# Two direct tiles fewer in the second edge phase of a graph network, with offsets in partitions of their own

## The chip, the cores and the metric

One core of a Trainium2 chip runs the whole program. The metric is device microseconds of one execution; times are given as the median of the runs, and the profile is of one further execution, with its own time beside it.

## What is computed

Two graph layers run one after the other over 6250 nodes with 96 features and 106250 edges that are sorted by destination (`src`, `dst`, and 32 attributes for each edge). Cut to what matters:

```
h = relu(layernorm(x))
edge_input = concat(h[src], edge_attr)
messages = gelu(edge_input @ mW1 + mb1) @ mW2 + mb2
gates = sigmoid(gelu(edge_input @ gW1 + gb1) @ gW2 + gb2)
aggregated = segment_sum(messages * gates, dst)
x = x + layernorm(h + update(h, aggregated))

h = relu(layernorm(x))
h_mean = segment_sum(h[src], dst) / max(degree, 1)
h_max = segment_max(relu(h @ W_pool + b_pool)[src], dst)
x = x + leaky_relu(batchnorm(h @ W_self1 + h_mean @ W_neigh1) + batchnorm(h @ W_self2 + h_max @ W_neigh2))
```

Each layer thus fetches a row of a node table for every edge, by the edge's source.

## The kernel before

Each engine has its own instruction stream, and semaphores tie them together. The stages follow each other: a preparation of the nodes that fills `table0` (192 floats a node) in DRAM; the first edge phase; an update of the nodes that fills `table1` (193 floats a node); the second edge phase; the output.

**Tiles and groups.** An edge phase walks over 208 groups (`NG`) of four tiles of 128 edges. A tile is normally fetched by one indirect DMA that POOL issues (`gather0` at L642, `gather1` at L691): 128 rows of the table land in one of four ring slots of `rows`. POOL may refill a slot only when PE has used the group that lies there (`rows_added`, `rows_summed`).

**Direct tiles.** 33 groups of each phase have their fourth tile fetched in another way, by single-row DMAs: SP issues 64 of its rows and ACT the other 64 (`fetch_direct`, L401), into one of two `direct_rows` buffers. The list `DIRECT` holds these groups, about one in six (8, 14, 20, ... 204). The rows of one tile are spread evenly over the groups of the walk between one direct group and the next, two groups ahead (`LEAD`). The byte offset of each row comes out of a register, and every 24 rows an instruction loads the registers from `direct_src` (L397). `direct_src` holds the offsets of three tiles and is filled by a small DMA a tile from `direct_offsets` (`load_sources`, L458). `direct_offsets` is made once at the start: SP loads the 33 x 128 node numbers (L430), and POOL multiplies them by the row's bytes of either table (L614), ahead of the first step of the preparation (L624, L629). The last group has one more tile of ten rows, the tail, which SP fetches alone (L494).

**The second edge phase.** For each group, PE turns the four tiles (L1042), DVE scans them along the edges for running maxima with a mask that says where a destination begins (L1320), PE turns the result back (L1050), ACT keeps the ends (L835), PE picks them into windows (L1030) and sums the rows (L1062), and DVE adds the windows up (L1307, L1313). The masks come by DMA from `same_dst`, one for two groups (`load_masks`, L533), into two halves of `stream`; a half is loaded when an older scan is done.

**What sets the order around the change.** SP's stream of the second phase is written out by `load1`, group by group: now and then a load of indices (L450), one `load_sources` a direct tile, a mask at every second group, and between these its share of the direct rows. ACT's stream has its share of the direct rows ahead of and behind its activations of a group. POOL's stream has nothing but gathers. There is no planner: the lists and the loops set the order.

```
DIRECT = [LEAD + (NG - 4 - LEAD) * (n + 1) // N_DIRECT for n in range(N_DIRECT)]

def tiles_gathered(at):
    return GROUP - (2 if at == NG - 1 else 1 if at in DIRECT else 0)
```

Of the kernel before, what the change touches and what calls it, by code (L numbers as in the profile page):

```python
# [29 lines left out]
P = 128  # L30
# [55 lines left out]

def tiles_gathered(at):


    return GROUP - (2 if at == NG - 1 else 1 if at in DIRECT else 0)  # L90


def landed(at):


    return 16 * sum(tiles_gathered(g) for g in range(at % RING, at + 1, RING))


def direct_in_work(at):


    n = next((n for n, group in enumerate(DIRECT) if at < group - LEAD), None)
    if n is None:
        return None
    first = DIRECT[n - 1] - LEAD if n else 0
    return n, at - first, DIRECT[n] - LEAD - first

# [28 lines left out]
def gnn(nc, x, src_lanes, src_direct, src_tail, dst_lanes, dst_next_lanes, dst_ext, edge_attr_t,  # L136
        mW1, mb1, mW2, mb2, gW1, gb1, gW2, gb2, uW1, ub1, uW2, ub2, ln_g, ln_b,
        W_self1, W_neigh1, W_pool, b_pool, W_self2, W_neigh2, g1, beta1, g2, beta2, out):
    with ExitStack() as ctx:
# [235 lines left out]
        def fetch_direct(engine, kind, step, phase, rows, first, landing, part=None):  # L375


            at = step.item()[0]
            work = direct_in_work(at)
            if work is None:  # L380
# [8 lines left out]
            for i in range(low, high):  # L389
                if i % PER_LOAD == 0:  # L390
                    if i == 0:
                        wait(engine, direct_loaded[phase][n % 3], 16 * (n // 3 + 1))
                        if n >= 2:
                            wait(engine, (rows_added, rows_summed)[phase], DIRECT[n - 2] + 1)
                        hold(engine, sp_passed if engine is nc.sync else act_passed)
                    count = min(PER_LOAD, rows - i)
                    nodes[kind] = nc.values_load_multi_w_load_instructions(  # L397
                        direct_src[0:1, n % 3, first + i:first + i + count], engines=[kind], min_val=0,
                        max_val=(N - 1) * width, skip_runtime_bounds_check_because="sources are node numbers")[1]
                to = first + i  # L400
                engine.dma_start(direct_bytes[to:to + 1, n % 2, 0:width],  # L401
                                 table_bytes[phase][0:1, bass.ds(nodes[kind][i % PER_LOAD], width)])\
                      .then_inc(landing[n % 2], 16)
        nodes = {}

        def direct_landed(pe, at, phase):

            n = DIRECT.index(at)
            pe.wait_ge(sp_rows[phase][n % 2], 16 * SP_ROWS * (n // 2 + 1))
            pe.wait_ge(act_rows[phase][n % 2], 16 * ACT_ROWS * (n // 2 + 1))  # L410
# [12 lines left out]
        def _(sp):  # L423
# [59 lines left out]
            def fetch_tail(phase):  # L483

                table, width = ((table0, ROW0), (table1, ROW1))[phase]
                buffer = N_DIRECT % 2
                sp.wait_ge((rows_added, rows_summed)[phase], DIRECT[N_DIRECT - 2] + 1)
                sp.wait_ge(tail_loaded, 16)
# [8 lines left out]
            def load0(step):  # L497
                at, slot, turn = step.item()
                if at % QUAD == 0 and at // QUAD + 2 < NG // QUAD:
                    wait(sp, rows_added, at - QUAD)  # L500
                    load_indices(at // QUAD + 2, index_loaded)
                    load_attributes(at // QUAD + 2)
                work = direct_in_work(at)
                if work and work[1] == LEAD + 2 and work[0] + 2 < N_DIRECT:
                    wait(sp, rows_added, DIRECT[work[0] - 1] + 1 if work[0] else 0)
                    load_sources(work[0] + 2, 0)
# [19 lines left out]
            for slot in range(RING):  # L526
                sp.wait_ge(gathered[slot], landed(NG - RING + slot))
            sp.wait_ge(rows_added, NG)
# [28 lines left out]
            def load1(step):  # L557
                at, slot, turn = step.item()
                if at % QUAD == 0 and at // QUAD + 2 < NG // QUAD:
                    wait(sp, rows_summed, at - QUAD)  # L560
                    load_indices(at // QUAD + 2, index1_loaded)
                work = direct_in_work(at)
                if work and work[1] == LEAD + 2 and work[0] + 2 < N_DIRECT:
                    wait(sp, rows_summed, DIRECT[work[0] - 1] + 1 if work[0] else 0)
                    load_sources(work[0] + 2, 1)
# [34 lines left out]
        def _(pool):  # L600
# [35 lines left out]
            def gather0(step):  # L636
# [3 lines left out]
                hold(pool, pool_passed)  # L640
                for j in range(tiles_gathered(at)):
                    nc.gpsimd.indirect_dma_start(  # L642
# [42 lines left out]
            def gather1(step):  # L685
# [3 lines left out]
                hold(pool, pool_passed)  # L689
                for j in range(tiles_gathered(at)):  # L690
                    nc.gpsimd.indirect_dma_start(  # L691
# [175 lines left out]
        def _(pe):  # L867
# [46 lines left out]
            def edges0(step):  # L914
# [19 lines left out]
                if (c := step.item(0)):  # L934
                    at, slot, turn = c
                    bank = 2 * (slot % 2)
                    wait(pe, gathered[slot], landed(at))
                    nc.tensor.matmul(ps[:, bank, 0:2 * ROW0], ident[:, :], rows[:, slot, 0:2 * ROW0],  # L938
                                     start=False, stop=True)
                    if at in DIRECT:  # L940
# [3 lines left out]
                        nc.tensor.matmul(ps[:, bank + 1, ROW0:2 * ROW0], ident[:, :],  # L944
                                         direct_rows[:, DIRECT.index(at) % 2, 0:ROW0],
                                         start=False, stop=True).then_inc(rows_added, 1)
                    elif at == NG - 1:
                        pe.wait_ge(tail_rows[0], 16 * TAIL_ROWS)
                        nc.tensor.matmul(ps[:, bank + 1, 0:ROW0], ident[:, :], direct_rows[:, N_DIRECT % 2, 0:ROW0],
                                         start=False, stop=False)  # L950
# [65 lines left out]
            def tile1(at, j):  # L1016

                if at in DIRECT and j == GROUP - 1:
                    return direct_rows[:, DIRECT.index(at) % 2, :]
                if at == NG - 1 and j == GROUP - 2:  # L1020
                    return direct_rows[:, N_DIRECT % 2, :]
                return rows[:, at % RING, j * ROW1:(j + 1) * ROW1]

            def edges1(step):
# [8 lines left out]
                if (c := step.item(0)):  # L1033
                    at, slot, turn = c
                    wait(pe, gathered1[slot], landed(at))
                    if at in DIRECT:
                        direct_landed(pe, at, 1)
# [383 lines left out]
```

## Time and profile before

| | |
|---|---|
| Median of 3 runs | 2248.56 us (2240.7 to 2249.3) |
| The profiled execution's own time | 2247.22 us |
| Its span, from first to last instruction | 2245.4 us |
| Mean granted TensorE clock | 0.926 of full speed |
| Busy: PE, DVE, POOL, ACT | 73%, 72%, 72%, 25% |
| First edge phase, gathers issued | 45.0 to 1043.2 us |
| Second edge phase, gathers issued | 1146.8 to 2159.9 us |

PE is TensorE, PEld its weight loads, DVE is VectorE, ACT ScalarE, POOL GpSimd, SP SyncE. A `q` behind an engine's name means its queue: instructions that issue DMAs, load registers or wait, and that don't count as busy time of the engine. A line such as L401 is the line of the kernel before. A releaser of "issue" means that the profile shows no other engine that ended the wait.

### The profile page before, as it was taken

Reading aid. Unit: us, or ns where it says so; the run is one execution under the profiler, and the core shown is the slowest. Engines: PE = TensorE matmul, PEld = TensorE weight load, DVE = VectorE, ACT = ScalarE, POOL = GpSimd, SP = SyncE. Lnnn points to the kernel's source line nnn. Section 1 sums busy time; section 2 is a strip of 40 time slices with the busy share of each in tenths; the row PEclk is TensorE's granted clock in tenths of the full one; section 3 lists DMA queues with packets and bytes.
Section 4 is the critical chain, followed back from the end, with each engine's and each line's share of the span. In section 5 each row is a group of like instructions: output and inputs, shape, how many; then the busy total and the mean of one; then the engine's idle time right before and its main releaser. Section 6 shows DMA issues by size and latency. Waiting matters only on the chain.

```text
span 2245.4 us, 53497 instructions
## 1 busy us (share of the span) xinstructions
PE 1642.3 (73%) x9097; PEld 1210.7 (54%) x9097; DVE 1619.0 (72%) x7012; ACT 571.2 (25%) x1744; POOL 1608.5 (72%) x1725
## 2 busy tenths in 40 slices
PE   6787787777777877778776667666776667676775
PEld 4454454444454554545555656655665656565652
DVE  6666666666666766667757877777887778777787
ACT  5222222222222222222642222222222222222212
POOL 4777777777777777774757777777777777777744
PEclk8999999999999999999879998999889988989886
DMA  6333333333333333332134555554554445454531
GB/s 211 97 97 95 97 98 97 98 98 98 98 97 99 98 98 92 98 98 71 52 100 119 126 124 122 126 126 120 123 125 124 119 122 124 120 125 123 120 97 65
DMA packets 151525, 243.41 MB, mean 108 GB/s; under 512 B 57608, under 2 KB 106769, under 8 KB 151185
## 3 DMA queue, kind: packets, MB, share of 16 engines
q0 software_dynamic: 76512, 157.21, 28.7%
q1 hardware_dynamic: 65788, 79.37, 12.0%
q10 hardware_dynamic: 8885, 3.42, 0.8%
q14 instruction: 264, 2.16, 0.3%
q8 instruction: 76, 1.25, 0.2%
HBM read 226.49 MB, written 13.26 MB: 107 GB/s over the span
## 4 chain that ended last, share of the span: by engine, by line
ACTq 24%; DMA 17%; issue 16%; DVE 16%; PE 9%; SPq 9%; ACT 7%; POOL 2%; DVEq 1%; POOLq 0%
ACTq L401 17%; DMA rows<-table,indices 13%; ACTq L397 6%; SPq L401 6%; DVE edge_work L1195 4%; DVE sum_feat L1223 3%; DMA stream<-same_dst 3%; ACT edge_work L774 2%; POOL rows L691 2%; PE ps L1030 2%; SPq L397 2%; ACT tanh L765 2%; PE ps L1042 1%; ACT ends L835 1%; DVE onehot L1214 1%
## 5 line engine op out<-in xcount | busy, mean ns | idle before, releaser
L691 POOL DMA_INDIRECT rows<-table,indices x797 | 755.8, 948 | 271.6 <-issue 258.0
L642 POOL DMA_INDIRECT rows<-table,indices x797 | 755.9, 948 | 253.3 <-issue 253.0
L835 ACT ACTIVATE ends<-ps,is_end 128x96 f32<-128x96 f32 x832 | 215.7, 342 | 790.9 <-PE ps L1050 359.6
L1320 DVE TENSOR_TENSOR_SCAN scanned<-stream,ps 96x512 f32<-96x512 f32 x208 | 252.4, 1214 | 196.6 <-issue 104.2
L931 PE MATMUL ps<-onehot,edge_work 128*97 128x128 f32 x1664 | 230.4, 283 | 204.3 <-DVE sum_feat L1223 192.5
L1214 DVE TENSOR_SCALAR onehot<-ps,dst_rel,gate 128x128 f32<-128x128 f32 x832 | 337.6, 406 | 45.1 <-DVE gate L1204 41.2
L931 PEld LDWEIGHTS ps<-onehot,edge_work 128*97 128x97 f32 x1664 | 194.4, 167 | 316.7 <-issue 278.6
L1030 PE MATMUL ps<-onehot,ends 128*96 128x128 f32 x1664 | 256.0, 303 | 120.5 <-ACT ends L835 89.2
L920 PE MATMUL ps<-w_edge,stream 128*128 128x384 f32 x832 | 311.3, 497 | 6.1 <-ACT edge_work L777 5.0
L1299 DVE TENSOR_SCALAR onehot<-ps,dst_rel 128x128 f32<-128x128 f32 x832 | 282.0, 339 | 33.3 <-PE ps L1062 31.3
L1062 PE MATMUL ps<-onehot,rows 128*97 128x128 f32 x1596 | 242.5, 299 | 78.9 <-DVE onehot L1299 78.2
L1030 PEld LDWEIGHTS ps<-onehot,ends 128*96 128x96 f32 x1664 | 215.9, 181 | 150.9 <-ACT ends L835 112.1
L1195 DVE CUSTOM_DVE_ANT_0 edge_work<-edge_work,ps 128x96 f32<-128x96 f32 x832 | 161.5, 249 | 145.4 <-ACT edge_work L774 141.6
L1062 PEld LDWEIGHTS ps<-onehot,rows 128*97 128x97 f32 x1596 | 205.8, 182 | 97.4 <-DVE onehot L1299 96.5
L774 ACT ACTIVATE edge_work<-ps 128x384 f32<-128x384 f32 x208 | 102.2, 491 | 574.4 <-issue 498.5
L1223 DVE TENSOR_TENSOR sum_feat<-sum_feat,ps 97x128 f32 x832 | 231.5, 278 | 2.8 <-PE ps L931 1.0
L1313 DVE TENSOR_TENSOR max_feat<-max_feat,ps 96x128 f32 x832 | 230.9, 278 | 1.3 <-DVE max_feat L1313 0.3
L1307 DVE TENSOR_TENSOR sum_feat<-sum_feat,ps 97x128 f32 x832 | 228.6, 275 | 0.4 <-issue 0.2
L920 PEld LDWEIGHTS ps<-w_edge,stream 128*128 128x128 f32 x832 | 157.5, 196 | 125.9 <-issue 45.3
L1042 PE MATMUL ps<-ident,rows 128*96 128x128 f32 x798 | 141.8, 304 | 103.2 <-DMA rows<-table,indices 99.6
L938 PE MATMUL ps<-rows,ident 128*128 128x384 f32 x416 | 178.5, 512 | 0.2 <-DMA rows<-table,indices 0.2
L1042 PEld LDWEIGHTS ps<-ident,rows 128*96 128x96 f32 x798 | 95.3, 139 | 127.8 <-DMA rows<-table,indices 121.7
(127 smaller groups left out, 1593.2 us busy)
## 6 DMA issues: line engine op xcount, KB each, us to landing
stream<-same_dst SPq DMA_DIRECT2D x104, 384.0 KB
direct_rows<-table SPq DMA_DIRECT2D x2122, 0.8 KB
direct_rows<-table SPq DMA_DIRECT2D x2122, 0.8 KB
direct_rows<-table ACTq DMA_DIRECT2D x2112, 0.8 KB
direct_rows<-table ACTq DMA_DIRECT2D x2112, 0.8 KB
rows<-table,indices POOLq DMA_INDIRECT x1594
stream<-in_edge_attr_t SPq DMA_DIRECT2D x52, 256.0 KB
table<-rows SPq DMA_DIRECT2D x13, 386.0 KB, 3.4
```

Source lines behind the costliest of these rows:

```text
L401: engine.dma_start(direct_bytes[to:to + 1, n % 2, 0:width], table_bytes[phase][0:1, bass.ds(nodes[kind][i % PER_LOAD], width)])\
L642: nc.gpsimd.indirect_dma_start(rows[:, slot, j * ROW0:(j + 1) * ROW0], None, table0[:, :], bass.IndirectOffsetOnAxis(ap=indices[:, at % (4 ...
L691: nc.gpsimd.indirect_dma_start(rows[:, slot, j * ROW1:(j + 1) * ROW1], None, table1[:, :], bass.IndirectOffsetOnAxis(ap=indices[:, at % (4 ...
L920: last = nc.tensor.matmul(ps[:, 2 * (slot % 2) + j, 0:2 * ROW0], stream[:, at // QUAD % 4, at % QUAD * P:(at % QUAD + 1) * P], w_edge[:, 2 ...
L931: last = nc.tensor.matmul(ps[0:D + 1, 4 + slot % 2, j * P:(j + 1) * P], msg[:, slot % 2, j, :], onehot[:, slot % 2, j, :], start=True, sto ...
L1030: last = nc.tensor.matmul(ps[0:D, 6 + slot % 2, j * P:(j + 1) * P], ends[:, slot % 2, j, :], onehot[:, slot, j, :], start=True, stop=True)
L1042: last = nc.tensor.transpose(ps[0:D, slot % 2, j * P:(j + 1) * P], tile1(at, j)[:, D + 1:ROW1], ident[:, :])
L1062: last = nc.tensor.matmul(ps[0:D + 1, 4 + slot % 2, j * P:(j + 1) * P], tile1(at, j)[:, 0:D + 1], onehot[:, slot, j, :], start=True, stop= ...
L1214: last = nc.vector.tensor_scalar(onehot[:, slot % 2, j, :], columns_ps, dst_rel[:, bass.ds(at * GROUP + j, 1)], gate[:, slot % 2, j:j + 1] ...
L1223: nc.vector.tensor_tensor(window, window, ps[0:D + 1, 4 + slot % 2, j * P:(j + 1) * P], ALU.add)\
L1299: last = nc.vector.tensor_scalar(onehot[:, slot, j, :], columns_ps, dst_rel[:, bass.ds(at * GROUP + j, 1)], None, ALU.is_equal)
L1320: nc.vector.tensor_tensor_scan(scanned[:, slot % 2, :], stream[0:D, slot, :], ps[0:D, slot % 2, :], 0.0, ALU.mult, ALU.max).then_inc(scan_ ...
```

## The change

Each edge phase gets its own list of direct tiles: the first keeps its 33 groups, the second has 31, spread over the same stretch (8, 15, 21, 28, ... 190, 197, 204). The node numbers of the two lists are loaded by two DMAs into partitions 0 to 32 and 64 to 94 of `direct_nodes`, and POOL multiplies either part by its own table's row bytes, in the same partitions of `direct_offsets`. POOL waits for both results ahead of the first step of the preparation. All else follows from the lists: which tiles are gathered, how many landings a wait counts, and which buffer PE reads.

```diff
-N_DIRECT = 33
-DIRECT = [LEAD + (NG - 4 - LEAD) * (n + 1) // N_DIRECT for n in range(N_DIRECT)]
+N_DIRECT = (33, 31)
+DIRECT = [[LEAD + (NG - 4 - LEAD) * (n + 1) // count for n in range(count)] for count in N_DIRECT]
+SECOND = 64
...
-def tiles_gathered(at):
+def tiles_gathered(at, phase):
...
-    return GROUP - (2 if at == NG - 1 else 1 if at in DIRECT else 0)
+    return GROUP - (2 if at == NG - 1 else 1 if at in DIRECT[phase] else 0)
...
-        direct_nodes = sb("direct_nodes", [N_DIRECT, P], I32)
-        direct_offsets = sb("direct_offsets", [N_DIRECT, 2, P], I32)
+        direct_nodes = sb("direct_nodes", [P, P], I32)
+        direct_offsets = sb("direct_offsets", [P, P], I32)
...
-            sp.dma_start(direct_nodes[:, :], src_direct).then_inc(nodes_loaded, 16)
+            for phase in range(2):
+                count = N_DIRECT[phase]
+                sp.dma_start(direct_nodes[SECOND * phase:SECOND * phase + count, :],
+                             src_direct[N_DIRECT[0] * phase:N_DIRECT[0] * phase + count, :]).then_inc(nodes_loaded, 16)
...
-                sp.dma_start(direct_src[0:1, n % 3, :], direct_offsets[n:n + 1, phase, :]).then_inc(direct_loaded[phase][n % 3], 16)
+                sp.dma_start(direct_src[0:1, n % 3, :], direct_offsets[SECOND * phase + n:SECOND * phase + n + 1, :]).then_inc(direct_loaded[phase][n % 3], 16)
...
-            pool.wait_ge(nodes_loaded, 16)
+            pool.wait_ge(nodes_loaded, 32)
             for phase, width in enumerate((ROW0, ROW1)):
-                nc.gpsimd.tensor_scalar(direct_offsets[:, phase, :], direct_nodes[:, :], 4 * width, None, ALU.mult)\
+                used = slice(SECOND * phase, SECOND * phase + N_DIRECT[phase])
+                nc.gpsimd.tensor_scalar(direct_offsets[used, :], direct_nodes[used, :], 4 * width, None, ALU.mult)\
                   .then_inc(offsets_made, 1)
+            pool.wait_ge(offsets_made, 2)
```

What it moves, at three places. The first is SP's queue in the second edge phase, from the mask of the direct tile with number 1 on: `direct_rows` are its single-row DMAs (`x21`: 21 in a row), `stream<-same_dst` the masks, `indices` and `direct_src` the small loads. Before, the 64 rows of this tile lie over six groups:

```order
L533 DMA stream<-same_dst 96x1024
L397 TENSOR_LOAD direct_src
L401 DMA direct_rows<-table 1x772 x21
L450 DMA indices<-in_src_lanes 128x16
L533 DMA stream<-same_dst 96x1024
L401 DMA direct_rows<-table 1x772 x3
L397 TENSOR_LOAD direct_src
L401 DMA direct_rows<-table 1x772 x18
L458 DMA direct_src<-direct_offsets 1x16x8
L533 DMA stream<-same_dst 96x1024
```

Now, in the same place:

```order
L537 DMA stream<-same_dst 96x1024
L398 TENSOR_LOAD direct_src
L402 DMA direct_rows<-table 1x772 x18
L454 DMA indices<-in_src_lanes 128x16
L537 DMA stream<-same_dst 96x1024
L402 DMA direct_rows<-table 1x772 x6
L398 TENSOR_LOAD direct_src
L402 DMA direct_rows<-table 1x772 x12
L462 DMA direct_src<-direct_offsets 1x16x8
L537 DMA stream<-same_dst 96x1024
```

Between two masks there are now 18 direct rows where 21 were; over the phase SP issues 1984 of them where it issued 2112, and ACT the same.

The second place is POOL ahead of and in the second edge phase. Before, with the last two steps of the node update ahead of it and the output's first steps behind:

```order
L666 TENSOR_TENSOR y_tile<-y_tile,scale_ln 128x384
L655 TENSOR_SCALAR var_eps<-mv 128x4
L659 TENSOR_TENSOR rstd<-var_eps,power 128x4
L691 DMA rows<-table,indices 128x193 x797
L705 TENSOR_TENSOR u_chunk<-sum_feat,stream 96x512 x8
```

Now:

```order
L672 TENSOR_TENSOR y_tile<-y_tile,scale_ln 128x384
L661 TENSOR_SCALAR var_eps<-mv 128x4
L665 TENSOR_TENSOR rstd<-var_eps,power 128x4
L697 DMA rows<-table,indices 128x193 x799
L711 TENSOR_TENSOR u_chunk<-sum_feat,stream 96x512 x8
```

There are 799 gathers in a row where 797 were; in the first phase there are 797 in both.

The third place is POOL at the start, with the semaphores that each instruction waits for. Before:

```order
L609 IOTA lane 128x1
L614 TENSOR_SCALAR direct_offsets<-direct_nodes 33x128 [waits nodes_loaded,columns_made]
L614 TENSOR_SCALAR direct_offsets<-direct_nodes 33x128
L624 TENSOR_SCALAR var_eps<-mv 128x4 [waits prep_stats]
L629 TENSOR_TENSOR rstd<-var_eps,power 128x4 [waits prep_eps]
```

Now:

```order
L613 IOTA lane 128x1
L619 TENSOR_SCALAR direct_offsets<-direct_nodes 33x128 [waits nodes_loaded,columns_made]
L619 TENSOR_SCALAR direct_offsets<-direct_nodes 31x128
L630 TENSOR_SCALAR var_eps<-mv 128x4 [waits offsets_made,prep_stats]
L635 TENSOR_TENSOR rstd<-var_eps,power 128x4 [waits prep_eps]
```

The second multiplication has 31 rows, and `var_eps` waits for `offsets_made` as well.

## Rows read from the trace of the kernel before

**Rows 1.** Instructions of the gathers: duration ns min/median/max, first and last start us.

```profile
L642 POOL DMA_INDIRECT rows<-table,indices x797: 945/949/1232, 45.0 to 1043.2; - x200
...
L691 POOL DMA_INDIRECT rows<-table,indices x797: 943/949/1110, 1146.8 to 2159.9; - x200
```

**Rows 2.** Waits of POOL, 1147 to 1495 us: us in total, times, longest.

```profile
POOL rows L691 <- issue: 84.3, 276, 0.3
```

**Rows 3.** Waits of POOL, 1495 to 2095 us.

```profile
POOL rows L691 <- issue: 158.1, 468, 2.4
```

**Rows 4.** Waits of SP's queue, 1495 to 2068 us.

```profile
SPq L533 <- DVE scanned L1320: 2.2, 9, 0.4
SPq L458 <- PE ps L1062: 0.8, 2, 0.4
SPq L450 <- PE ps L1062: 0.6, 2, 0.4
```

**Rows 5.** Waits of SP's queue, 60 to 1045 us.

```profile
SPq L458 <- PE ps L944: 38.7, 23, 4.4
...
SPq L450 <- PE ps L955: 0.4, 2, 0.2
```

**Rows 6.** Index loads of SP (L458), 1494 to 2068 us, as in rows 1.

```profile
L458 SPq DMA_DIRECT2D direct_src<-direct_offsets x20: 529/548/1153, 1494.8 to 2067.9; - x20
```

**Rows 7.** Chain of waits, 1800 to 1820 us: start us, us, what.

```profile
1808.26 6.78 DMA stream<-same_dst
```

**Rows 8.** Instructions in order of time, 1805 to 1819 us: start, us, idle before.

```profile
1813.25 0.95 POOL L691 DMA_INDIRECT rows<-table,indices  x1 [2.41 <-issue]
...
1816.74 0.95 POOL L691 DMA_INDIRECT rows<-table,indices  x1 [1.29 <-issue]
1816.99 1.22 DVE L1320 TENSOR_TENSOR_SCAN scanned<-stream,ps 96x512 f32<-96x512 f32 x1 [1.75 <-issue]
```

**Rows 9.** Issues of SP at L401 and L533, 1495 to 2068 us, as rows 1.

```profile
L401 SPq DMA_DIRECT2D direct_rows<-table x1216: 224/228/498, 1495.5 to 2067.6; - x174
...
L533 SPq DMA_DIRECT2D stream<-same_dst x58: 320/420/1527, 1501.4 to 2063.9; - x58
```

**Rows 10.** Busy time by stretch: PE, PEld, DVE, ACT, POOL, PEclk, DMA.

```profile
1150.00:2160.00 1010.00, 695.28 (x5034) 612.81 (x5032) 781.58 (x2653) 223.77 (x875) 752.35 (x795) 0.91 0.50 123
...
1247.00:1254.00 7.00, 5.19 (x28) 4.86 (x29) 3.32 (x11) 1.77 (x8) 5.25 (x6) 0.62 0.48 121
```

**Rows 11.** Chain of waits at the start, 1 to 10 us.

```profile
1.66 4.40 DMA direct_nodes<-in_src_direct
...
7.56 1.05 POOL rstd L629
8.84 1.18 ACT self_feat L740 x3
```

**Rows 12.** Instructions in order of time at the start, 0 to 9 us.

```profile
1.66 0.42 SPq L430 DMA_DIRECT2D direct_nodes<-in_src_direct  x1
...
7.25 0.23 POOL L624 TENSOR_SCALAR var_eps<-mv 128x4 f32<-128x4 f32 x1
```

**Rows 13.** DMA queue of SP on the page: packets, MB, share of 16 engines.

```profile
q1 hardware_dynamic: 65788, 79.37, 12.0%
```

**Rows 14.** Waits of ACT, 1495 to 2095 us.

```profile
ACT ends L835 <- PE ps L1050: 195.4, 57, 5.6
ACT ends L835 <- issue: 160.0, 36, 5.7
```

**Rows 15.** Matmuls of one group in order of time, 1246 to 1256 us.

```profile
1250.01 1.09 PE L1042 MATMUL ps<-ident,rows 128*96 128x128 f32 x4 [1.02 <-DMA rows<-table,indices]
...
1250.90 0.85 PE L1050 MATMUL ps<-ident,scanned 96*128 96x96 f32 x4
...
1251.54 1.92 PE L1062 MATMUL ps<-onehot,rows 128*97 128x128 f32 x8
...
1253.25 1.91 PE L1030 MATMUL ps<-onehot,ends 128*96 128x128 f32 x8
```

More of the change, by code:

```diff
@@ L84, in walk_edges, with landed, direct_in_work @@
         body(Step(s // RING, s % RING, RING, NG))
-def tiles_gathered(at):
-    return GROUP - (2 if at == NG - 1 else 1 if at in DIRECT else 0)
[L93 to L102, printed above, removed]
+def tiles_gathered(at, phase):
+    return GROUP - (2 if at == NG - 1 else 1 if at in DIRECT[phase] else 0)
+def landed(at, phase):
+    return 16 * sum(tiles_gathered(g, phase) for g in range(at % RING, at + 1, RING))
+def direct_in_work(at, phase):
+    n = next((n for n, group in enumerate(DIRECT[phase]) if at < group - LEAD), None)
     if n is None:
         return None
-    first = DIRECT[n - 1] - LEAD if n else 0
-    return n, at - first, DIRECT[n] - LEAD - first
+    first = DIRECT[phase][n - 1] - LEAD if n else 0
+    return n, at - first, DIRECT[phase][n] - LEAD - first
 def share(rows, step, steps):
@@ L378, in fetch_direct @@
             at = step.item()[0]
-            work = direct_in_work(at)
+            work = direct_in_work(at, phase)
             if work is None:
@@ L393, in fetch_direct @@
                         if n >= 2:
-                            wait(engine, (rows_added, rows_summed)[phase], DIRECT[n - 2] + 1)
+                            wait(engine, (rows_added, rows_summed)[phase], DIRECT[phase][n - 2] + 1)
                         hold(engine, sp_passed if engine is nc.sync else act_passed)
@@ L406, in direct_landed @@
         def direct_landed(pe, at, phase):
-            n = DIRECT.index(at)
+            n = DIRECT[phase].index(at)
             pe.wait_ge(sp_rows[phase][n % 2], 16 * SP_ROWS * (n // 2 + 1))
@@ L485, in fetch_tail @@
                 table, width = ((table0, ROW0), (table1, ROW1))[phase]
-                buffer = N_DIRECT % 2
-                sp.wait_ge((rows_added, rows_summed)[phase], DIRECT[N_DIRECT - 2] + 1)
+                buffer = N_DIRECT[phase] % 2
+                sp.wait_ge((rows_added, rows_summed)[phase], DIRECT[phase][-2] + 1)
                 sp.wait_ge(tail_loaded, 16)
@@ L502, in load0 @@
                     load_attributes(at // QUAD + 2)
-                work = direct_in_work(at)
-                if work and work[1] == LEAD + 2 and work[0] + 2 < N_DIRECT:
-                    wait(sp, rows_added, DIRECT[work[0] - 1] + 1 if work[0] else 0)
+                work = direct_in_work(at, 0)
+                if work and work[1] == LEAD + 2 and work[0] + 2 < N_DIRECT[0]:
+                    wait(sp, rows_added, DIRECT[0][work[0] - 1] + 1 if work[0] else 0)
                     load_sources(work[0] + 2, 0)
@@ L561, in load1 @@
                     load_indices(at // QUAD + 2, index1_loaded)
-                work = direct_in_work(at)
-                if work and work[1] == LEAD + 2 and work[0] + 2 < N_DIRECT:
-                    wait(sp, rows_summed, DIRECT[work[0] - 1] + 1 if work[0] else 0)
+                work = direct_in_work(at, 1)
+                if work and work[1] == LEAD + 2 and work[0] + 2 < N_DIRECT[1]:
+                    wait(sp, rows_summed, DIRECT[1][work[0] - 1] + 1 if work[0] else 0)
                     load_sources(work[0] + 2, 1)
@@ L640, in gather0 @@
                 hold(pool, pool_passed)
-                for j in range(tiles_gathered(at)):
+                for j in range(tiles_gathered(at, 0)):
                     nc.gpsimd.indirect_dma_start(
@@ L689, in gather1 @@
                 hold(pool, pool_passed)
-                for j in range(tiles_gathered(at)):
+                for j in range(tiles_gathered(at, 1)):
                     nc.gpsimd.indirect_dma_start(
@@ L1016, in tile1 @@
             def tile1(at, j):
-                if at in DIRECT and j == GROUP - 1:
-                    return direct_rows[:, DIRECT.index(at) % 2, :]
+                if at in DIRECT[1] and j == GROUP - 1:
+                    return direct_rows[:, DIRECT[1].index(at) % 2, :]
                 if at == NG - 1 and j == GROUP - 2:
-                    return direct_rows[:, N_DIRECT % 2, :]
+                    return direct_rows[:, N_DIRECT[1] % 2, :]
                 return rows[:, at % RING, j * ROW1:(j + 1) * ROW1]
```

16 lines of the change are left out of this document (8 added, 8 removed).

## The prediction

> **What bounds the kernel now.** I read the two gather lines first: both edge phases issue the same 797 gathers on POOL, and each line gives the first and the last start [rows 1]. The first phase needs 1043.2 - 45.0 = 998.2 us for its 796 steps, 1.254 us a step. The second needs 2159.9 - 1146.8 = 1013.1 us. The median gather is 949 ns in both, so the second phase holds 14.9 us in which POOL stood still; the first holds none.
>
> The waits of POOL say where they lie. Up to 1495 us it loses 84.3 us before 276 gathers, 0.305 each and never over 0.3: this is the plain gap between two gathers [rows 2]. From 1495 to 2095 us it loses 158.1 before 468, 0.338 each and up to 2.4 [rows 3]. Less 468 x 0.305 = 142.7, 15.4 us are stalls, and so all of them come late in the phase.
>
> Who is late? "issue" names nobody, so I went to the queues that carry the direct tiles. SP waits only 2.2 + 0.8 + 0.6 = 3.6 us between 1495 and 2068 us [rows 4]: it is full. In the first phase it waits 38.7 + 0.4 = 39.1 us of the 985 between 60 and 1045 [rows 5]. SP's speed is read from its index loads, one per direct tile: 20 from 1494.8 to 2067.9, so 573.1 / 19 = 30.16 us a tile, of which 3.6 / 19 = 0.19 is waiting: 29.97 us of work [rows 6]. POOL's own pace: 202 groups / 33 tiles = 6.121 groups a tile, 6.121 x 4 - 1 = 23.48 gathers x 1.254 = 29.45 us. SP needs 0.52 us more for each tile than POOL, and runs 30.16 - 29.45 = 0.71 slower; over 19 tiles 13.5 us, nearly the 15.4.
>
> How a full SP stops POOL shows at 1808 us. SP issues the row masks (L533) between its direct rows. One goes out at 1808.26, and the chain of waits has 6.78 us of DMA behind it [rows 7]; DVE's scan starts only at 1816.99, and POOL, whose ring of four slots is freed by PE behind that scan, shows gaps of 2.41 and 1.29 us in the same microseconds [rows 8].
>
> **The change, part by part.** All sums are made against the profiled execution, 2247.2 us; it stands 1.3 below the median of 2248.56.
>
> *Two direct tiles fewer in the second phase.* SP and ACT each issue 2112 - 1984 = 128 rows less. A row costs SP a 0.228 us issue and what lies around it [rows 9]; the cost of a tile is already in the 29.97. A tile now covers 202 / 31 = 6.516 groups. The masks and indices on SP follow the groups, not the tiles: per group half a mask and a quarter of an index load, some 0.36 us with the gaps (0.42 us a mask [rows 9], and the index load taken as the same; an estimate), so 0.395 more groups add 0.14. SP's work becomes 30.1 us a tile, against POOL's 25.06 gathers x 1.254 = 31.43. SP goes from 0.52 us too slow to 1.3 us (4.2%) too fast. The first phase is the model for that: there SP idles 39.1 / 985 = 4.0%, and POOL has no stall at all [rows 1, 5]. So I take all 14.9 us as gone. Bounds: 0 if the stalls have another cause, 14.9 at most, as POOL cannot issue without its gap.
>
> *Two gathers more on POOL.* 2 x 1.254 = 2.5 us, all on the path, since POOL then bounds the phase. The Trainium skill's "SBUF — State Buffer" (SBUF: two separate sides, the "DVE blocks DMA" trap) speaks against moving tiles to POOL: a DMA from its queue can starve while DVE holds a port that both share. If each of the two gathers doubled, the sum would be 2 us more, 2238. Here the longest of 797 is 1110 ns beside a median of 949 [rows 1], with DVE busy 77% of the phase [rows 10]; the trace does not show it, and 2.5 stays.
>
> *The start.* The offsets are computed by POOL ahead of its first `var_eps`, and the chain runs through them: the load of direct_nodes issued at 1.66 us takes 4.40, then come POOL's two multiplications, rstd at 7.56 and ACT at 8.84 [rows 11, 12]. Three things are added: the second load's issue (the first took 0.42 us on SP [rows 12]), its landing behind the first, and POOL's wait for its own two results. The lower bound is 0.4 (issue alone). The upper bound is 2.3: the second load lands as much as half a load (2.2) later, and 0.1 for the wait. I take 1.0, nearer the lower end, since the two loads overlap and the wait is one of POOL for itself, of which var_eps to rstd shows 7.56 - 7.25 - 0.23 = 0.08 us [rows 11, 12]. ACT works almost without a pause from 8.84 until the tables are stored, so the start of the first gather moves by as much. The Trainium skill's "DMA: Bandwidth & Descriptors" (Why a DMA increments its semaphore by 16 and not by 1) says that a load from SP uses the largest number of engines up to 16 that divides its rows: 11 for 33 rows, 1 for 31. With the mean packet of SP's queue, 0.12 x 16 x 2245 / 65788 = 66 ns [rows 13], 28 more in a line would make it some 1.8 us instead of 1.0, an estimate, and the sum 2236.6.
>
> *Nothing else.* The first phase keeps its list; its offsets come from a row of their own as before. direct_src, the ring and the tail's buffer keep their turn (33 and 31 are both odd), and the last two direct groups, 197 and 204, stay. Behind the last gather (2159.9) the path is as before; if PE follows more closely there up to 2 us may go, which I keep for the range.
>
> Sum: 2247.2 - 14.9 + 2.5 + 1.0 = 2235.8, so **2236 us**. That is 0.56% under the median; the border of 0.5%, about what a measurement of this kernel can tell from no change, lies at 2237.3.
>
> **The rivals.**
>
> *ACT takes SP's place.* ACT issues the other 64 rows of each tile between its own instructions. From 1495 to 2095 us its activations at L835 waited 160.0 us in 36 cases on nothing but its own queue [rows 14], and picking the maxima waits for them. Against it: ACT sheds as many rows as SP, and waits longer for PE (195.4) than for itself. If half of the stalls are ACT's and stay: 2247.2 - 7.5 + 2.5 + 1.0 = 2243.
>
> *The stalls stay.* The mask needs 6.78 us to land [rows 7] and its buffer is free only when an older scan is done; if that loop sets the pace, SP's relief buys nothing: 2247.2 + 2.5 + 1.0 = 2250.7. Against it: the same masks flow until 1495 us without a stall [rows 2], while SP used up its lead.
>
> *Slower: PE at the low clock.* In the stretch from 1247 to 1254 us, with a granted clock of 0.62 in the mean [rows 10], one group costs PE 1.09 + 0.85 + 1.92 + 1.91 = 5.77 us [rows 15], over POOL's 31.43 / 6.516 = 4.82. With the direct tiles on time PE's waits fall differently, and if it is granted 1.2 GHz for long stretches, PE becomes the bound at 0.95 us a group. It decides once the ring's slack is gone: to eat the 11.4 us gained and lose 11.2 more takes (11.4 + 11.2) / 0.95 = 24 groups of such excess, which gives 2258. Against it: the phase has 0.91 in the mean, and PE is busy 695 of 1010 us [rows 10].
>
> *It does not do what it says.* The order of the instructions shows 799 gathers and 1984 rows in the second phase; I give this no chance of its own.
>
> **How the numbers follow.** Forecast 0.65, ACT 0.2, stalls stay 0.1, low clock 0.05. The forecast's own range is 2233 (start 0.4, tail -2) to 2239 (start 2.3 and one stall of 2 us left). The range reaches from 2232, a microsecond below it, as the runs of before themselves lie between 2240.7 and 2249.3, to 2246, so that it takes in the ACT case; it leaves out the other two. The border of 0.5% cuts through the forecast: 0.52 of its 0.65 is faster, the rest of it, the ACT case and the stalls that stay are within 0.5% (0.13 + 0.2 + 0.1 = 0.43), and the low clock is the 0.05 slower.
>
> **What would show it.** Right: 799 gathers in about 1000.7 us from first to last start (798 x 1.254), POOL's longest gap in the second phase near 0.3 us, SP with some 40 us of waits in it, the first gather of the first phase near 46 us. Wrong: gaps of 1 to 2 us that remain with SP idle (ACT or the masks), a phase of over 1005 us, a first gather after 48 us, or a granted clock well below 0.9 in the second phase.

## The result and the profile after

The change takes 2228.66 us in the median of 6 runs (2227.09 to 2230.85), against 2247.66 of 6 runs of before (2240.7 to 2249.3): a ratio of 0.9914, 95% interval 0.9898 to 0.993. It is faster, and 3.3 us below the lower end of the predicted range. The profiled execution took 2230.43 us with a span of 2228.6, at a granted clock of 0.928 (before 0.926), so it stands 1.8 above its median.

The instructions of the gathers and of the scan, after (duration ns min/median/max, first and last start us):

```profile
L648 POOL DMA_INDIRECT rows<-table,indices x797: 942/947/1231, 46.4 to 1042.5; - x200
...
L697 POOL DMA_INDIRECT rows<-table,indices x799: 942/946/1110, 1148.7 to 2147.3; - x200
...
L1326 DVE TENSOR_TENSOR_SCAN scanned<-stream,ps x208: 1205/1216/1218, 1160.2 to 2152.0; 96x512 f32<-96x512 f32 x104
```

The scan of before, in the same view:

```profile
L1320 DVE TENSOR_TENSOR_SCAN scanned<-stream,ps x208: 1207/1216/1219, 1157.9 to 2168.5; 96x512 f32<-96x512 f32 x104
```

With [rows 1] and the two spans these starts cut the execution into five parts:

| Part | before | after | difference | predicted |
|---|---|---|---|---|
| to the first gather | 45.0 | 46.4 | +1.4 | +1.0 |
| first phase, first to last gather | 998.2 | 996.1 | -2.1 | 0 |
| to the first gather of the second phase | 103.6 | 106.2 | +2.6 | 0 |
| second phase, first to last gather | 1013.1 | 998.6 | -14.5 | -12.4 |
| last gather to the end of the span | 85.5 | 81.3 | -4.2 | 0 |
| span | 2245.4 | 2228.6 | -16.8 | -11.4 |

The largest miss is in the last row but one. The stretch between the phases, 2.6 us longer here, is 102.5 to 106.4 us over all runs whose first phase has 33 tiles, with either list in the second, so the 2.6 us lie within its scatter. So does the first phase, which the change leaves alone: it takes 995.6 to 998.2 us in these runs.

The last scan of before started 2168.5 - 2159.9 = 8.6 us behind the last gather; after, 2152.0 - 2147.3 = 4.7.

Waits after, 1495 to 2095 us (us in total, times, longest), to be read beside [rows 3, 14]:

```profile
POOL rows L697 <- issue: 146.5, 480, 0.3
PE ps L1048 <- DMA rows<-table,indices: 127.4, 94, 3.3
...
ACT ends L841 <- issue: 48.3, 12, 5.2
```

POOL has its plain gap of 0.305 before each gather and no other; its longest gap, 2.4 before, is 0.3. PE's wait for gathers has grown to 127.4 us; before, it was

```profile
PE ps L1042 <- DMA rows<-table,indices: 37.2, 40, 2.2
```

So POOL is the bound now.

Waits of SP's queue after, 1150 to 2147 us:

```profile
SPq L462 <- PE ps L1068: 71.0, 28, 5.0
SPq L537 <- DVE scanned L1326: 18.9, 10, 10.6
```

SP waits 71.0 + 18.9 = 89.9 us in this phase, where the prediction looked for some 40.

POOL at the start, in order of time (start, us, idle before), to be read beside [rows 11, 12]:

```profile
6.37 1.17 POOL L619 TENSOR_SCALAR direct_offsets<-direct_nodes 33x128 int32<-33x128 int32 x2 [4.39 <-DMA direct_nodes<-in_src_direct]
7.75 0.24 POOL L630 TENSOR_SCALAR var_eps<-mv 128x4 f32<-128x4 f32 x1 [0.21 <-POOL direct_offsets L619]
```

The offsets in the same view before, with one load of 33 rows:

```profile
6.22 1.06 POOL L614 TENSOR_SCALAR direct_offsets<-direct_nodes 33x128 int32<-33x128 int32 x2 [4.24 <-DMA direct_nodes<-in_src_direct]
```

`var_eps` starts 0.50 us later than before (7.25): the loads have landed 0.15 us later, the two multiplications take 0.11 more, and POOL waits 0.21 for its own results. The first gather starts 1.4 us later; the 0.9 between the two is not traced.

### The profile page after: what moved, and what is told of

Read it like the earlier page. It is cut to its first block, busy times and chain, and to the rows that moved or that the text cites. A ratio compares the mean times of both kernels' runs of the same rounds, so it can differ in the third digit from the quotient of the medians.

```text
span 2228.6 us, 52968 instructions
## 1 busy us (share of the span) xinstructions
PE 1637.2 (73%) x9097; PEld 1201.5 (54%) x9097; DVE 1627.9 (73%) x7012; ACT 571.2 (26%) x1744; POOL 1606.9 (72%) x1727
## 4 chain that ended last, share of the span: by engine, by line
DMA 26%; ACTq 22%; DVE 14%; issue 14%; PE 11%; ACT 6%; POOL 5%; DVEq 1%; POOLq 0%
DMA rows<-table,indices 26%; ACTq L402 16%; ACTq L398 6%; POOL rows L697 5%; DVE edge_work L1201 3%; DVE sum_feat L1229 3%; PE ps L1048 2%; ACT edge_work L780 2%; ACT tanh L771 2%; PE ps L1068 1%; DVE onehot L1220 1%; PE ps L937 1%; PE ps L1036 1%; PE ps L961 1%; PE ps L944 1%
## 5 line engine op out<-in xcount | busy, mean ns | idle before, releaser
L648 POOL DMA_INDIRECT rows<-table,indices x797 | 754.2, 946 | 253.0 <-issue 252.4
L1036 PE MATMUL ps<-onehot,ends 128*96 128x128 f32 x1664 | 250.3, 298 | 89.0 <-ACT ends L841 58.3
L1036 PEld LDWEIGHTS ps<-onehot,ends 128*96 128x96 f32 x1664 | 211.3, 178 | 122.4 <-ACT ends L841 81.1
L1048 PEld LDWEIGHTS ps<-ident,rows 128*96 128x96 f32 x800 | 86.4, 135 | 249.2 <-DMA rows<-table,indices 244.5
L1068 PEld LDWEIGHTS ps<-onehot,rows 128*97 128x97 f32 x1600 | 211.1, 185 | 16.6 <-DVE onehot L1305 14.8
```

Of the source, the lines that this page charges most:

```text
L648: nc.gpsimd.indirect_dma_start(rows[:, slot, j * ROW0:(j + 1) * ROW0], None, table0[:, :], bass.IndirectOffsetOnAxis(ap=indices[:, at % (4 ...
L1036: last = nc.tensor.matmul(ps[0:D, 6 + slot % 2, j * P:(j + 1) * P], ends[:, slot % 2, j, :], onehot[:, slot, j, :], start=True, stop=True)
L1048: last = nc.tensor.transpose(ps[0:D, slot % 2, j * P:(j + 1) * P], tile1(at, j)[:, D + 1:ROW1], ident[:, :])
L1068: last = nc.tensor.matmul(ps[0:D + 1, 4 + slot % 2, j * P:(j + 1) * P], tile1(at, j)[:, 0:D + 1], onehot[:, slot, j, :], start=True, stop= ...
```

## The experiments

All kernels are edits of the changed one; "33 and 33" stands for `N_DIRECT = (33, 33)` with everything else of the change kept. Two quantities serve throughout. **Stalls** are POOL's idle time on "issue" in the second phase less 0.305 us a gap, as the prediction took it (before: 258.0 - 795 x 0.305 = 15.5). **ACT's rows under way** at 1800 us are the direct rows that ACT has issued since 1100 us less half of the packets that its DMA queue has moved, since each row is one packet of data and one of 4 bytes. This is the count of one instant, and it moves by several rows: in the kernel before it is 1585 - 3161 / 2 = 4.5 at 1900 us.

| Label: tiles, rows on SP/ACT | time, us | ratio to before (95%) | stalls | under way | us per row |
|---|---|---|---|---|---|
| before: 33 and 33, 64/64 | 2247.66 | | 15.5 | 15 | 0.2350 |
| e1: 33 and 33 | 2249.16 | 0.9991 to 1.0015 | 17.7 | 13 | 0.2365 |
| e2: 33 and 33, 60/68 | 2249.68 | 0.9988 to 1.0014 | 21.7 | 16 | 0.2355 |
| e5: 33 and 33, 68/60 | 2250.33 | 1.0006 to 1.0036 | 21.2 | 5 | 0.2365 |
| e6: 33 and 33, 32 a load | 2251.3 | 1.0002 to 1.0028 | 23.8 | 16 | 0.2377 |
| e9: 33 and 33, third mask | 2249.27 | 0.9999 to 1.0016 | 11.9 | 14.5 | 0.2353 |
| e14: 33 and 33, half masks | 2246.83 | 0.998 to 1.0009 | 15.7 | 15 | 0.2360 |
| e16 to e18: row's length, start, both | 2249.0 to 2249.8 | 0.9992 to 1.0027 | 17.5 to 19.1 | 8.5 to 11.5 | 0.2348 to 0.2370 |
| after: 33 and 31, 64/64 | 2228.66 | 0.9898 to 0.993 | 0 | 7 | 0.2435 |
| e4: 33 and 31, 68/60 | 2229.86 | 0.9896 to 0.9935 | 0 | 5 | 0.2445 |
| e3: 33 and 32 | 2228.5 | 0.9891 to 0.9931 | 0 | 12 | 0.2374 |
| e7: 33 and 29 | 2232.7 | 0.9899 to 0.9954 | 0 | 0 | 0.2636 |
| e12: 33 and 33, 56/64 | 2227.43 | 0.9887 to 0.9935 | 0 | 6 | 0.2441 |
| e13: 33 and 33, 64/56 | 2224.88 | 0.9871 to 0.9921 | 0 | 0 | 0.2435 |

The last column is 518 us divided by the direct rows that SP and ACT together issued between 1550 and 2068 us.

### The list or the layout: e1, e3, e7

```
-N_DIRECT = (33, 31)
+N_DIRECT = (33, 33)    # e3: (33, 32), e7: (33, 29)
```

e1, expected: 

> The new layout of the offsets and the two loads with the old lists (33 direct tiles in either phase). Theory A (SP's queue is too full with 33 tiles, and the list is all that counts): the stalls are back, some 15 us in the second phase, the scan stands some 9 us behind the last gather, and the time is that of before plus about 1 us for the start, 2248 to 2250 us. Theory C (a part of the gain is the layout: addresses, partitions, a shorter gather step of 1.251 instead of 1.254 us): 4 us or more under before, 2243 or less, with a gather median of 946 ns.

e3, expected: 

> 32 tiles in the second phase. Theory A: 202 / 32 = 6.31 groups a tile, 24.25 gathers x 1.2513 = 30.35 us against SP's 30.05: SP is just fast enough, so the stalls are nearly gone and one gather is saved against 31: 2227 to 2231 us, scans 6 to 9 us behind the gathers. Theory B (each tile counts alike, half of the relief gives half of the gain): 2238 us.

e7, expected: 

> 29 tiles in the second phase. All theories that see POOL as the bound once the stalls are gone: four gathers more than with 33, two more than with 31, 2 x 1.2513 = 2.5 us over the change: 2231 us, no stall, the last scan 4 to 5 us behind the last gather as with 31. If a further relief of the queues still gains something: 2228 or less.

e1 keeps the new layout and is no faster than before, to within 0.15%: the gain comes from the list. Its gathers and scan, and its waits from 1495 to 2095 us:

```profile
L697 POOL DMA_INDIRECT rows<-table,indices x797: 940/946/1109, 1145.1 to 2158.4; - x200
```

```profile
POOL rows L697 <- issue: 159.3, 466, 3.3
ACT ends L841 <- issue: 144.5, 33, 5.4
DVE scanned L1326 <- issue: 112.5, 54, 3.7
```

"DVE scanned <- issue" is the scan that waits for its mask; in the change that row is 0.2 us. Between 33 and 32 tiles lies a cliff, not a slope: one tile less takes all 17.7 us of stalls and the late tail, and each further one costs POOL a gather (e7: 2232.7 us, with its last scan 6.0 us behind the last gather, where 4 to 5 were expected).

### Is it SP? e2, e4, e5, e6

```
-SP_ROWS, ACT_ROWS, PER_LOAD, EARLY = 64, 64, 24, 3
+SP_ROWS, ACT_ROWS, PER_LOAD, EARLY = (64, 60), (64, 68), 24, 3    # e2; e4, e5: (64, 68), (64, 60)
...
+SP_ROWS, ACT_ROWS, PER_LOAD, EARLY = 64, 64, 32, 3                # e6
```

e2, expected: 

> 33 tiles in both phases, but in the second SP issues 60 of a tile's rows and ACT 68. Theory A (SP): four rows less a tile take 4 x 0.33 = 1.3 us off SP's 29.97, 28.7 against POOL's 29.45, so the stalls go as they did with 31 tiles, and without the two gathers more: 2225 to 2229 us. Theory B (ACT is as full and as much to blame): ACT's four rows more make it worse, 2250 us or more, with ACT's own queue as the releaser of most of its waits.

e4, expected: 

> 31 tiles in the second phase as in the change, but there SP issues 68 rows of a tile and ACT 60. Theory A (SP): SP's work rises to 30.1 + 1.3 = 31.4 us a tile, POOL's pace with 25.06 gathers x 1.2513 is 31.36, so SP is full again: its waits in the second phase fall from 90 us to under 30, the scans fall back to 9 us or more behind the gathers, and some stalls return: 2230 to 2238 us. Theory B (ACT): no slower than the change, 2226 to 2229.

e5, expected: 

> 33 tiles in both phases; in the second SP issues 68 of a tile's rows and ACT 60. Theory A (SP is the queue that holds the phase at 64 and 64): four rows more are 4 x 0.33 to 0.38 us, 1.3 to 1.5 a tile, over 33 tiles 43 to 50 us on the path: 2290 us or more, SP without waits. Theory B (ACT is the one): ACT is relieved, the stalls shrink, 2240 us or less. Theory D (both stand near the limit, and whichever gets more rows holds the phase): slower than before, 2260 us or more, with ACT's own queue as releaser of few of its waits (under 100 us) and SP full.

e6, expected: 

> 33 tiles in both phases, but registers are loaded for 32 rows at a time instead of 24: two loads a tile instead of three on SP and on ACT. Theory D (both queues near the limit): a load of some 1.5 us less a tile, with each load perhaps 0.3 longer, takes 1 us off both queues, so the stalls go without a gather more: 2224 to 2230 us, scans 6 to 8 us behind the gathers. If something else holds the phase (masks, DVE, PE), the stalls stay: 2245 or more.

Four rows a tile off SP (e2), or a register load off it (e6), and the stalls stay. In e2 SP idles 46.5 us of the 573 between 1495 and 2068, and it is now ACT's own queue that is late (160.0 before [rows 14]):

```profile
ACT ends L841 <- issue: 258.8, 56, 5.8
```

In e6 each tile has one load less, yet SP waits only 5.0 us of these 573: its rows became longer to issue. The mean issue of a row on SP, the duration of the instruction from 1550 to 2068 us, is 0.252 us in before, 0.254 in e1, 0.263 in e6 and 0.233 in the change. So SP's 29.97 us of work a tile was not a sum of instructions with prices of their own. With 31 tiles, four rows more on SP (e4) bring no stall back, and SP still waits 43.5 us from 1150 to 2147, against what the theory expected.

### Is it the masks? e9, e10, e11

From 1495 to 2095 us a mask lands 8.7 us after its issue in the trace of before, 4.5 in the change, by the updates of its semaphores. A third pair of mask buffers in a tile that is idle there takes that wait off the loop:

```
...
-wait(sp, scan_done, 2 * pair + 2 - RING)
+wait(sp, scan_done, 2 * pair + 2 - 6)
...
-if at >= RING and at % 2 == 0:
-    load_masks(at // 2)
+if RING <= at < NG - 2 and at % 2 == 0:
+    load_masks(at // 2 + 1)
```

e9, expected: 

> 33 tiles in both phases, but the row masks get a third pair of buffers (in edge_work, idle in the second phase), so that a mask is issued one pair of groups earlier. Theory M (the loop of the masks is what stops POOL): with two pairs of buffers four groups cost scan pair 5.0 + SP's lateness 5.9 + landing 8.7 = 19.6 us (late in the trace of before), over POOL's 16 - 4/6.12 = 15.35 gathers x 1.254 = 19.2; with three pairs the same 19.6 are spread over six groups of 28.9, so the stalls fall from 17.7 to under 3 us, DVE waits under 10 us for its mask between 1495 and 2095 us, and the time is 2226 to 2232. Theory R (SP and ACT cannot issue 128 rows in 6.12 groups of POOL, whatever the masks do): the stalls stay above 10 us, PE now waits for direct rows, and the time is 2240 to 2250.

e10, expected: 

> The change as it is (33 and 31) with the third pair of mask buffers. Theory M: DVE hardly waits for its mask there (0.2 us from 1495 to 2095), so nothing can be gained: 2226 to 2231. Were the masks still to cost something under the change, the time would fall below 2224 and the last scan would start under 4 us behind the last gather.

e11, expected: 

> 33 and 32 tiles with the third pair of mask buffers. Theory M: no stalls with two pairs of buffers, none with three: 2226 to 2230, the same as with two. If the masks cost something at 32 tiles (they land in 6.4 us late in that phase, against 4.5 with 31), up to 2 us less.

The theory of the masks fell. Waits of e9 from 1495 to 2095 us:

```profile
ACT ends L845 <- issue: 216.9, 48, 5.5
...
DVE scanned L1330 <- issue: 24.1, 15, 4.2
...
PE ps L1052 <- DMA direct_rows<-table: 7.3, 3, 3.5
```

The scan's wait for its mask falls from 112.5 to 24.1 us, ACT's lateness grows from 144.5 to 216.9 and PE begins to wait for direct rows. The stalls are 11.9 us, but the last scan starts at 2168.7, as before (2168.5): the time stays. With 31 tiles (e10) it is 2230.95 us (0.9913 to 0.9949), with 32 (e11) 2231.49 (0.9914 to 0.9938): no gain. The late mask is not what sets the pace.

### The rows of both queues together: e12, e13

In each run with 33 tiles and all rows SP and ACT together issue one row in 0.2348 to 0.2377 us, however they share them. POOL's pace of 1.2514 us a gather, the change's, asks for 23.48 x 1.2514 / 128 = 0.2296 with 33 tiles, 0.237 with 32 and 0.245 with 31. Where rows come no faster than 0.2356, only the first falls short. A pace read while POOL stalls would show little by itself, since everything then goes at the pace of the stalled phase. But the rows fall behind before the stalls begin: from 1200 to 1450 us, where POOL has none [rows 2], SP's and ACT's queues of before moved 524 + 531 packets of 772 bytes, one in 0.237 us.

From the DMA queues, 1100 to 1800 us, before (packets, MB, share; issues by ACT):

```profile
q10 hardware_dynamic: 2736, 1.06, 0.9%
...
direct_rows<-table ACTq DMA_DIRECT2D x1383, 0.8 KB
```

and after:

```profile
q10 hardware_dynamic: 2616, 1.02, 0.8%
...
direct_rows<-table ACTq DMA_DIRECT2D x1315, 0.8 KB
```

1383 - 2736 / 2 = 15 rows under way, against 1315 - 2616 / 2 = 7. The decisive edit takes 8 rows of a tile from one queue and leaves the other alone (e13 with the two numbers exchanged); these 8 rows are not fetched at all:

```
+if phase and n >= 2:
+    rows = 56 if engine is nc.sync else 64
 low, high = share(rows, k, steps)
...
```

e12, expected: 

> 33 tiles in both phases; in the second phase, from the third tile on, SP fetches 56 rows a tile in place of 64 and ACT 64 as before (8 rows of each of these tiles are left out). Theory Q (the rows of both queues together are moved no faster than one in 0.2356 us there: 573.1 us / 19 / 128 in the trace of before, 0.235 to 0.238 in each run with 33 tiles however the rows were split): 120 rows need 28.3 us a tile, under POOL's 29.45, so the stalls fall under 4 us, the backlog of ACT's rows at 1800 us falls from 13 to 15 to under 8, and the time is 2224 to 2230. Theory ACT (ACT with 64 rows at this pace is late on its own account): the stalls stay above 10 us and the time is 2240 to 2250.

e13, expected: 

> The same with SP at 64 rows and ACT at 56 (again 8 rows of each tile from the third on are left out). Theory Q: the same as with 56 and 64, 2224 to 2230, stalls under 4 us. Theory SP (SP with 64 rows at this pace is full on its own account, as the prediction had it): stalls above 10 us and 2240 to 2250.

Either queue relieved ends all stalls. Gathers of e12, with 33 tiles:

```profile
L699 POOL DMA_INDIRECT rows<-table,indices x797: 942/946/1109, 1145.6 to 2141.4; - x200
```

and the waits of e13 from 1495 to 2095 us, where SP has its 64 rows as in e1:

```profile
POOL rows L699 <- issue: 146.1, 479, 0.3
...
DVE scanned L1328 <- issue: 0.3, 1, 0.3
```

If SP with 64 rows were too slow by itself, e13 would stall; if ACT were, e12 would. Neither does, and the queue that kept its 64 rows issues them faster too: SP's take 0.233 us in e13 (0.254 in e1), ACT's 0.234 in e12 (0.257 in e1). So what made them long is common to both queues.

SP's own work is not far off, however: in e13 it waits 10.1 us of the 573 between 1495 and 2068, so its 64 rows need some 29.38 - 0.5 = 28.9 us a tile (an estimate), 0.5 less than POOL, and not 0.52 more. Here 29.38 is POOL's 23.48 x 1.2514, and 10.1 us over some 19.5 tiles are 0.5 a tile. e5 is a case of its own: with 68 rows SP is full (3.9 us of waits in 573) although its rows are short (0.234 us) and few of ACT's are under way (5), so there SP's own issuing looks like the bound; no run tested that further.

### What makes the limit: e14 to e18

```
+lanes = D if pair < 2 else D // 2                          # e14: masks of 48 partitions
...
-N_DIRECT = (33, 31)
+N_DIRECT = (34, 32)                                        # e15
...
+width = 4 * (ROW0, ROW1 if n < 2 else ROW0)[phase]         # e16, e18: 768 bytes
...
+direct_nodes[used, :], 4 * ROW0, None, ALU.mult            # e17, e18: multiples of 768
```

e14, expected: 

> 33 tiles in both phases with 128 rows each; from the third pair on a mask is loaded into 48 of its 96 partitions (192 KB in place of 384; the scans of the other 48 use old masks). Theory Q with shared engines (masks and rows go through the same DMA engines, so half a mask leaves room for rows): the backlog of ACT's rows at 1800 us falls from 13 to 15 to under 8, the mean issue of a row on SP from 0.254 to about 0.235, the stalls under 8 us, and the time is 2226 to 2238. Theory Q with a plain limit (a row has its price whatever else moves): nothing changes, 2245 to 2252, backlog 12 or more.

e15, expected: 

> 34 tiles in the first phase, where no masks move, and 32 in the second. A tile there takes POOL 5.94 x 4 - 1 = 22.76 gathers x 1.254 = 28.5 us, so the rows must go at 28.5 / 128 = 0.223 us each. Theory Q with shared engines: the first phase has room (backlog of ACT's rows at 800 us of 3 at 33 tiles), so no stall there, one gather less on POOL, 2226 to 2229 (SP's own work, about 28.2 us a tile, just fits). Theory Q with a plain limit of 0.2356 us a row: 30.2 us a tile, 34 x 1.7 = 56 us of stalls in the first phase, 2275 to 2290.

e16, expected: 

> 33 tiles in both phases; in the second, from the third tile on, a direct row is fetched with 768 of its 772 bytes, from the same offsets (multiples of 772; the last column keeps an older row's value). If the length of the row makes the limit of 0.2356 us a row there (in the first phase, with rows of 768 bytes, they go at 0.2276 us without a backlog), the backlog of ACT's rows at 1800 us falls from 13 to 15 to under 8, the stalls under 5 us and the time is 2224 to 2230. If the length has no part in it: backlog 12 or more, 2245 to 2252.

e17, expected: 

> 33 tiles in both phases; in the second the direct rows keep 772 bytes but are fetched from multiples of 768 (so from wrong places in the table). If the start of the row makes the limit: backlog under 8 at 1800 us, stalls under 5 us, 2224 to 2230. If not: backlog 12 or more, 2245 to 2252.

e18, expected: 

> Both edits together: from the third tile on 768 bytes from multiples of 768, as in the first phase. If the form of the row (length or start) makes the limit, 2224 to 2230 and a backlog under 8 at 1800 us. If it is what else runs in the second phase (the gathers of 772-byte rows, the other work of the queues), nothing changes: 2245 to 2252, backlog 12 or more.

Half the bytes of the masks leave the pace and the time as they were (15 rows under way, 0.2360 us a row), and so do the length and the start of the rows. There 8.5 to 11.5 rows were under way, between the "under 8" and the "12 or more" of the expectations; the stalls of 17.5 to 19.1 us and the times decide it. e15 took 2250.18 us (ratio 1.0014, interval 1.0 to 1.0028), between the two forecasts. Its first phase:

```profile
L648 POOL DMA_INDIRECT rows<-table,indices x796: 940/946/1232, 45.6 to 1055.1; - x199
```

The 996.1 us of the change have become 1009.5, and POOL idles 267.2 us on "issue" before 795 gathers, where the change has 252.4 before as many: 14.8 us of stalls. But the rows are not held up: from 30 to 800 us ACT issued 1641 and its queue moved 3278 / 2, so 2 are under way. The limit of the second phase does not hold in the first; with 34 tiles something else is late there. SP is not full (26.1 us of waits between 200 and 1000), and ACT's activations wait 421.0 us for their own queue in that stretch, against 409.5 in the change, but no run tested ACT there. What keeps the second phase at 0.2356 us a row stays open: taking away half of the masks' bytes does not change it, nor does the form of the rows. The gathers, whose rows have 772 bytes there and 768 in the first phase, were not changed.

### The start: e8

```
-for phase in range(2):
-    sp.dma_start(direct_nodes[SECOND * phase:SECOND * phase + count, :], ...)
+sp.dma_start(direct_nodes[:, :], src_direct)    # 128 rows, padded on the host
```

e8, expected: 

> The change with one load of 128 rows of node numbers (the unused rows filled with group 0's numbers) instead of two loads of 33 and 31. If the second load costs the start what the first gather's start shows (46.4 us beside 45.0 of before, and 45.6 to 46.5 in the runs with two loads): first gather near 45.3 us and 0.5 to 1 us less, 2228 us. If the wait of POOL for its own results is what costs: no difference, 46 us.

2231.05 us (0.9905 to 0.9956), no difference to the change that the scatter lets one see. POOL starts on the offsets at 6.01 in place of 6.37 us:

```profile
6.01 1.17 POOL L616 TENSOR_SCALAR direct_offsets<-direct_nodes 33x128 int32<-33x128 int32 x2 [4.03 <-DMA direct_nodes<-in_src_direct]
```

The first gather starts at 45.6 us, as it does in e3 and e16 with two loads. Two loads in place of one thus cost 0.36 us on POOL, less than the scatter of the first gather (45.1 to 46.5 us over the runs with two loads).

## Why the prediction was right and wrong

- **The stalls go** (-14.9): right, POOL's longest gap is 0.3 us. With 33 tiles and 64 rows on either queue they are 15.5 (before) and 17.7 (e1).
- **The cause, "SP needs 0.52 us more for each tile than POOL"**: wrong as it was put. SP looked full because its rows took longer to issue while rows of both queues were held up; the pace of one row in 0.2356 us is that of SP and ACT together (e12, e13). The 30.16 us a tile that it used are 128 rows at 0.2356. The term that was mis-sized is SP's 29.97 us of work a tile: with rows that are not held up it is some 28.9, less than POOL's 29.45. The two ways of reading give nearly the same threshold, and so the same forecast for 31 tiles: that the stalls went as forecast owes something to luck. They part on 60/68, 68/60 and 32 a load, where SP's account failed each time (e2, e4, e5, e6), and in e13, where SP keeps its 64 rows and nothing stalls. The shorter rows also fit SP's 89.9 us of waits in place of 40. The stretch at 1808 us was misread as well: POOL's gaps of 2.41 and 1.29 us end at 1813.25 and 1816.74, ahead of the scan at 1816.99 that the mask issued at 1808.26 held up [rows 8], so it was not this mask that POOL waited for.
- **Two gathers more** (+2.5): right. The steps are 998.6 / 798 = 1.2514 us; the 2.1 us that both phases are shorter beside that come from gathers of 946 and 947 ns in this execution in place of 949, and e9, e10 and e16 show 949 with the new layout. The Trainium skill's "SBUF — State Buffer" (SBUF: two separate sides, the "DVE blocks DMA" trap) warns that gathers can starve under DVE; the longest is 1110 ns again [rows 1], and no run here shows it.
- **The start** (+1.0): right in size, +1.4 here, +0.1 to +1.5 over the runs with two loads; but only 0.50 of it is seen at POOL, of which the later landing is 0.15 and POOL's wait for itself 0.21, where up to 2.2 and 0.1 were allowed. The rule on engines and rows in the Trainium skill's "DMA: Bandwidth & Descriptors" (Why a DMA increments its semaphore by 16 and not by 1) led to an estimate of 1.8; the trace does not agree with that, as POOL starts on two loads 0.15 us later than on one of 33 rows, and 0.36 later than on one of 128.
- **"Behind the last gather the path is as before"**: this is the step that failed in the sum. While rows were held up the scan trailed POOL, and this lag stood in the path a second time, at the end: 8.6 us from the last gather to the last scan, 4.7 after. (A late mask is not needed for it: in e9, with the masks early, the lag is 11.0.) The tail is 4.2 us shorter (85.5 to 81.3), where 0 was in the sum and 2 in the range. e1 has the old lag (8.7), e3, e12 and e13 the new one (4.7), and from the last scan to the end it is 75.9 to 77.3 us in every run: the lag is paid in full.
- **The rivals**: ACT did not take SP's place with 31 tiles (48.3 us on its own queue, from 160.0 [rows 14]); in e2, where it has 68 rows, its own queue holds it up for 258.8 us while the rows of both keep their pace of 0.2355. The masks do not set the pace (e9). The granted clock of the second phase is 0.92, after 0.91 [rows 10], so the low clock did not come.

The median lies 7.1 us under the forecast. Of that the tail is 4.2; the shorter gathers of this execution are 2.1 in each phase, and 1.8 is its distance from the median; the start (0.4) and the stretch between the phases (2.6) go the other way. Stalls of 15.5 to 17.7 and a tail of 4.2, less two gathers of 2.5 and a start of about 1, make 16 to 18.5 us; the medians differ by 19.0, of which the rest is within the scatter of single runs. No version that computes everything was faster than the change by more than can be measured.

## What to carry to other kernels

A queue that never waits is not yet the bound: its instructions may be long because what they feed is held up, so compare the same instruction's mean duration in a stretch with slack, and count issues against packets moved. Where two queues feed one resource, take load off one of them at a time; moving it between them tells little. And where an engine trails the bottleneck by some us, that lag is paid once more at the end of the phase, so a change that ends the stalls can also shorten the tail.

## What the runs showed of the hardware

- Single-row DMAs of 768 or 772 bytes from SP's and ACT's queues went together at one in 0.2348 to 0.2377 us at most in the second phase, with 8.5 to 16 of ACT's under way at 1800 us (5 in e5, where SP was full). At 0.2374 (e3) 12 were under way and nothing stalled; at 0.2435 there were 7 or fewer. In the first phase e15 issued 3513 between 200 and 1000 us, one in 0.2277, with 2 under way at 800.
- A row took 0.252 us to issue on SP in before, 0.254 in e1 and 0.233 in the change; with 33 tiles and 8 rows a tile fewer on ACT alone it was 0.233 on SP too (e13).
- In SP's queue with such rows a mask of 384 KB took 8.7 us from issue to landing (before), half a mask 8.9 (e14), and a whole one 4.5 where the rows were not held up (the change).
- A third buffer for the mask shortened the scan's wait from 112.5 to 24.1 us and moved the time by nothing.
